# Cross attention's key sums on VectorE by reduction instead of on GpSimd by addition

**Trace summary.** One profiled execution on the slowest core, in us unless ns is written; L12 is line 12 of the kernel. 1 busy time (PEld: TensorE's weight loads), 2 busy tenths in 40 slices (PEclk: granted clock), 3 DMA queues, 4 the chain that ended last, 5 costly groups with the idle time before them and its releaser, 6 DMA issues. The chain is left out here.

```text
span 3320.1 us, 56193 instructions
## 1 busy us (share of the span) xinstructions
PE 3072.1 (93%) x17542; PEld 2679.7 (81%) x17542; DVE 2292.6 (69%) x3256; ACT 1778.5 (54%) x3312; POOL 1537.1 (46%) x1225
## 2 busy tenths in 40 slices
PE   7997989999999999998999899999998999997978
PEld 6766988888788888887888888888888888885867
DVE  4551158787777878787878787878787878784234
ACT  2332246666566666666656656566666656653321
POOL 0002225556555464646565646464646565543230
PEclk9998999999999999999999999999999999997989
DMA  1115410101011111111110101010101010103521
GB/s 58 30 31 189 146 63 9 53 19 45 26 38 31 32 31 32 32 37 29 34 50 14 51 12 51 12 51 12 51 15 51 12 54 11 32 9 107 188 86 44
DMA packets 206069, 156.44 MB, mean 47 GB/s; under 512 B 149872, under 2 KB 181088, under 8 KB 204592
## 3 DMA queue, kind: packets, MB, share of 16 engines
q1 hardware_dynamic: 196096, 132.78, 13.9%
q10 hardware_dynamic: 8832, 16.52, 1.3%
q0 software_dynamic: 816, 3.19, 0.2%
HBM read 113.92 MB, written 34.87 MB: 45 GB/s over the span
## 5 line engine op out<-in xcount | busy, mean ns | idle before, releaser
L820 POOL TENSOR_TENSOR ca_keysum<-ca_keysum,ca_weights 128x448 f32<-128x448 f32 (+1 forms) x704 | 943.9, 1341 | 58.4
L970 DVE TENSOR_TENSOR ca_weights_lo<-ca_weights,ca_weights_hi 128x448 fp32r<-128x448 f32 (+1 forms) x832 | 808.5, 985 | 23.6 <-ACT ca_weights_hi L877 22.7
L864 ACT ACTIVATE ca_weights<-ca_bank 128x448 f32<-128x448 f32 (+1 forms) x832 | 451.7, 544 | 548.7 <-POOL ca_keysum L820 265.0
L802 POOL TENSOR_TENSOR ca_q_lo<-ca_q_raw,ca_q_hi 128x448 fp32r<-128x448 f32 x64 | 97.0, 1516 | 1088.9 <-ACT ca_q_hi L841 1088.9
L945 DVE TENSOR_TENSOR ca_keymax<-ca_bank,ca_keymax 128x448 f32<-128x448 f32 (+1 forms) x704 | 435.2, 618 | 202.8 <-ACT ca_weights L864 192.0
L86 PE MATMUL ca_bank<-split_w_hi,split_ctx_hi 128*128 128x256 f32 (+1 forms) x1664 | 478.5, 288 | 7.8 <-DVE ca_keymax L945 7.8
L877 ACT ACTIVATE ca_weights_hi<-ca_weights 128x448 fp32r<-128x448 f32 (+1 forms) x832 | 455.2, 570 | 45.3 <-PE ca_out L88 35.1
L956 DVE TENSOR_TENSOR ca_weights<-ca_weights,ca_max_wide 128x1792 f32<-128x1792 f32 (+1 forms) x256 | 419.8, 1661 | 85.0 <-PE ca_max_wide L1090 85.0
L88 PE MATMUL ca_bank<-split_w_hi,split_ctx_lo 128*128 128x256 f32 (+1 forms) x1664 | 466.4, 280 | 0.0
L87 PE MATMUL ca_bank<-split_w_lo,split_ctx_hi 128*128 128x256 f32 (+1 forms) x1664 | 465.5, 280 | 0.0
L86 PE MATMUL ca_bank<-split_ctx_hi,split_w_hi 128*128 128x384 f32 (+1 forms) x1024 | 371.8, 363 | 89.9 <-DVE ca_keymax L945 80.2
(11 more groups left out here) (169 smaller groups left out, 5604.7 us busy)
## 6 DMA issues: line engine op xcount, KB each, us to landing
split_ctx_raw<-ctx SPq DMA_DIRECT2D x45, 768.0 KB, 5.6
qT<-qp_q_stage ACTq DMA_DIRECT2D x32, 448.0 KB, 2.5
ca_q_raw<-qT SPq DMA_DIRECT2D x64, 224.0 KB, 2.9
oT<-ca_out_stage SPq DMA_DIRECT2D x64, 224.0 KB, 2.8
oe_o_raw<-oT SPq DMA_DIRECT2D x32, 448.0 KB, 3.5
split_ctx_raw<-ctx SPq DMA_DIRECT2D x15, 696.0 KB, 4.7
qp_w_raw<-w_q SPq DMA_DIRECT2D x32, 256.0 KB, 2.7
oe_wo_raw<-w_o SPq DMA_DIRECT2D x32, 256.0 KB, 2.7
```

The costliest lines, as they stand in the source:

```text
L802: nc.gpsimd.tensor_tensor(qlo[:, b], qraw[:], qhi[:, b].bitcast(F32), ALU.subtract).then_inc(q_lo, 1)
L820: nc.gpsimd.tensor_tensor(su[0:w], su[0:w], pr[0:w, c], ALU.add).then_inc(sum_ok, 1)
L864: nc.scalar.activation(pr[0:w, c], bank[0:w, c % NBANK, 0:NQ], ACT.Copy).then_inc(s_out, 1)
L970: nc.vector.tensor_tensor(ptl[0:w, c % RING], pr[0:w, c], pth[0:w, c % RING].bitcast(F32), ALU.subtract).then_inc(lo_ok, 1)
```

**Timings so far.**

| what | value |
|---|---|
| time, median of 3 | 3322.64 us (3321.96 to 3323.66) |
| profiled execution's own time | 3321.86 us |
| its span in the profile | 3320.1 us |
| TensorE matmul busy | 3072.1 us, 93% |
| VectorE busy | 2292.6 us, 69% |
| ScalarE busy | 1778.5 us, 54% |
| GpSimd busy | 1537.1 us, 46% |
| 1200 to 1600 us: TensorE, VectorE, ScalarE, GpSimd | 372.94, 311.24, 247.39, 228.40 us |
| 1600 to 2000 us: the same | 380.84, 320.27, 245.02, 212.29 us |

**Reference program.**

```python
hidden_states = jnp.concatenate([context, latents], axis=1)
q = (latents @ Wq).reshape(b, q_len, N_KV_HEADS, N_GROUPS, HEAD_DIM)
k = (hidden_states @ Wk).reshape(b, kv_len, N_KV_HEADS, HEAD_DIM)
v = (hidden_states @ Wv).reshape(b, kv_len, N_KV_HEADS, HEAD_DIM)
scores = jnp.einsum('bqhgd,bkhd->bhgqk', q, k) * scale
attn = jax.nn.softmax(scores.astype(jnp.float32), axis=-1)
out = jnp.einsum('bhgqk,bkhd->bqhgd', attn, v)
```

**Patch.** The twelve additions of a head on GpSimd go. VectorE reduces chunks 0 to 7 over the chunk axis in one `tensor_reduce`, placed after the fourth low half of the second stretch, and at the end of the head chunks 8 to 11 in another one; two `tensor_tensor` additions then join the two results and the last chunk of 20 keys. The second result uses the tile of the maxima. ScalarE's wait before it overwrites a chunk, and TensorE's before it turns the sum, are counted in the four new steps.

```diff
--- before.py
+++ after.py
@@ -674,6 +674,8 @@
 NMAX = NCH - 1
 CX = NG * DC
 CHUNKS = NJ * NCH
+NSUM = 4
+SUM_AT = 2 * PART
 
 
 def group_chunks(g):
@@ -808,17 +810,6 @@
                     nc.gpsimd.tensor_tensor(clo[:, c, s], craw[:, g % 2, c, 0:GW[g]], chi[:, c, s].bitcast(F32),
                                             ALU.subtract).then_inc(c_lo, 1)
 
-            def sums(unit, j, part):
-                for c in PARTS[part]:
-                    w = CW[c]
-                    need(pool, exp_ok, unit, NJ * NPART, j * NPART + part + 1)
-                    if c == 1:
-                        need(pool, st_ps, unit, NJ, j)
-                        nc.gpsimd.tensor_tensor(su[:], pr[:, 0], pr[:, 1], ALU.add).then_inc(sum_ok, 1)
-                    elif c > 1:
-                        need(pool, sum_ok, unit, NJ * NMAX, j * NMAX + c - 1)
-                        nc.gpsimd.tensor_tensor(su[0:w], su[0:w], pr[0:w, c], ALU.add).then_inc(sum_ok, 1)
-
             def run(unit, first, last):
                 for j in range(NJ):
                     if j == NJ - 1 and not last:
@@ -826,10 +817,9 @@
                         low_ctx(unit, 3)
                     if not (last and j == NJ - 1):
                         low_queries(unit, j + 1)
-                    for part in range(NPART):
-                        sums(unit, j, part)
-                        if j == 2 and not last and part < 2:
-                            low_ctx(unit, part)
+                    if j == 2 and not last:
+                        low_ctx(unit, 0)
+                        low_ctx(unit, 1)
 
             low_queries((0, 0), 0)
             sequences(pool, run)
@@ -860,7 +850,7 @@
                 w = CW[c]
                 need(act, s_ps, unit, CHUNKS, j * NCH + c + 1)
                 need(act, lo_ok, unit, CHUNKS, (j - 1) * NCH + c + 1)
-                need(act, sum_ok, unit, NJ * NMAX, (j - 1) * NMAX + max(c, 1))
+                need(act, sum_ok, unit, NJ * NSUM, (j - 1) * NSUM + (1 if c < SUM_AT else 2 if c < NCH - 1 else NSUM))
                 nc.scalar.activation(pr[0:w, c], bank[0:w, c % NBANK, 0:NQ], ACT.Copy).then_inc(s_out, 1)
 
             def exponentials(unit, j, part):
@@ -970,6 +960,20 @@
                 nc.vector.tensor_tensor(ptl[0:w, c % RING], pr[0:w, c], pth[0:w, c % RING].bitcast(F32),
                                         ALU.subtract).then_inc(lo_ok, 1)
 
+            def first_sums(unit, j):
+                need(dve, exp_ok, unit, NJ * NPART, j * NPART + 2)
+                need(dve, st_ps, unit, NJ, j)
+                nc.vector.tensor_reduce(su[:], pr[:, 0:SUM_AT].rearrange("p c q -> p q c"), AX_X, ALU.add).then_inc(sum_ok, 1)
+
+            def last_sums(unit, j):
+                need(dve, exp_ok, unit, NJ * NPART, (j + 1) * NPART)
+                nc.vector.tensor_reduce(mx[:], pr[:, SUM_AT:NCH - 1].rearrange("p c q -> p q c"), AX_X, ALU.add).then_inc(sum_ok, 1)
+                need(dve, sum_ok, unit, NJ * NSUM, j * NSUM + 2)
+                nc.vector.tensor_tensor(su[:], su[:], mx[:], ALU.add).then_inc(sum_ok, 1)
+                need(dve, sum_ok, unit, NJ * NSUM, j * NSUM + 3)
+                w = CW[-1]
+                nc.vector.tensor_tensor(su[0:w], su[0:w], pr[0:w, NCH - 1], ALU.add).then_inc(sum_ok, 1)
+
             def divide(unit, j):
 
                 need(dve, sb_ps, unit, NJ, j)
@@ -1004,12 +1008,15 @@
                     divide(unit, j)
                 for n in range(RING):
                     low_weights(unit, j, n)
+                    if n == 3:
+                        first_sums(unit, j)
                     if j % 2 == 0:
                         kv((6 + n, 7 + n))
                     elif 5 + n < NK:
                         kv((5 + n, 6 + n))
                 if j % 2 == 0:
                     kv((6 + RING, NV))
+                last_sums(unit, j)
 
             def run(unit, first, last):
                 for j in range(NJ):
@@ -1097,7 +1104,7 @@
 
             def turn_sum(unit, j):
 
-                need(pe, sum_ok, unit, NJ * NMAX, j * NMAX)
+                need(pe, sum_ok, unit, NJ * NSUM, j * NSUM)
                 need(pe, acc_out, unit, NJ, j - 1)
                 for q in range(4):
                     last = nc.tensor.transpose(acc[0:PAIR, j % 2, q * P:(q + 1) * P], su[:, q * PAIR:(q + 1) * PAIR], idn[:])
```

**Effect.** Change in run time: +8.8%.

The kernel takes 3615.89 us (3612.12 to 3621.57) where it took 3323.15 us: 1.0879 times as long, 95% interval 1.0859 to 1.0898. That is 293 us slower; the forecast was 3180 us, with an upper end of 3400.

What follows compares the result with a forecast made beforehand. TensorE was taken to bound cross attention, with gaps opened by GpSimd. Some 200 to 250 us given back, less about 90 taken back, left a gain of roughly 140 us: 3180 us, within 3080 to 3400.

Steps and rivals of the forecast that it cites:

- What bounded the kernel before: In cross attention, TensorE bounds, busy 373 to 381 of every 400 us, with gaps in the stretches where scores are made.
- The drag of GpSimd: VectorE's 832 subtractions for low weights fall from 0.985 to 0.62 us without GpSimd's sums, giving back 304 us.
- The gain of the relief: On the path, the 265 us of waits and the VectorE-bound score stretch give back some 200 to 250 us.
- The price of the reductions: Per head on VectorE, at about 1.04 ns an element: 3.9 + 2.0 us, with two additions 7.1 us.
- the strongest other side: Reductions reading every 1792 bytes cost twice an element, 5.9 us more a head, about 3500 us; all slower outcomes 0.31.
- What the new work costs where it stands: First reduction falls where VectorE idles; work before the maxima and fuller VectorE queues take back about 90 us.
- A wait counted as gone: ScalarE's copy of the next scores waits 265.0 us for GpSimd's sums; removing the sums removes that wait.

**Why the prediction was wrong.**

The main cause: VectorE's two reductions read elements 1792 bytes apart, at 1.80 and 1.86 ns each instead of 1.08 and 1.12 ns. With the same counts read as neighbours they took 3.88 and 2.00 us in place of 6.45 and 3.33 us, and the kernel 3368.8 us in place of 3615.9: 247 us of a loss of 293.

The whole account, from three runs: relieving GpSimd with the reductions left out gave 3128.2 us, a gain of 195; the sums on VectorE at full speed took back 241 (3368.8); the steps took 247 more (3615.9). The forecast of 3180 us was 436 us too low: 247 of that are the steps, and the other 189 stand at the durations that were assumed.

- **What bounded the kernel before.** Said: TensorE, with gaps that GpSimd's sums and its drag on VectorE opened. It held. With the reductions left out the kernel took 0.9412 of the time before, with TensorE busy 95% of the span.
- **The drag of GpSimd.** Said: the 832 low halves of the weights fall from 0.985 to 0.62 us. They fell to 0.643. The Trainium skill, SBUF — State Buffer, section Who interferes with whom, says that a VectorE instruction with two inputs in SBUF contends with a GpSimd one that reads SBUF. The trace agrees: the instruction took 1.03 us beside GpSimd's additions and 0.60 to 0.62 us in a pause of GpSimd of 20 us.
- **The gain of the relief.** Said: 200 to 250 us. Measured: 195, with two additions a head still in it. Right mechanism, size just under the lower edge. GpSimd's sums were put at 944 us; that leaves out the first addition of each head, another 91.8 us.
- **The price of the reductions: the first step that failed.** It was taken at 1.04 ns an element from rows of instructions that read neighbours: 5.9 us a head, against 9.77. That the steps might cost was named as the strongest other side, with its size wrong: it was put at twice the price an element, 5.9 us more a head and a kernel of 3500 us, and it was 3.9 us more and 3616 us. The 44 us a head that this was reckoned with came near the 44.5 us that a head took on average in the changed kernel; but a head took 39.8 us before, so 44 us would have given nearly 3600 us and not 3500. The Trainium skill, Advanced Engine Details and Errata, section SBUF Cachelines, says that SBUF has lines of 16 bytes and that at least two hits in a line are needed to absorb the access latency. The runs agree: with 8 bytes between elements of four bytes the reduction took 3876 ns, the same as with neighbours; with 16 bytes the shorter one took 3359 ns, as with 1792 (3325). That rule made the slow case the likely one, and the prediction gave all slower outcomes together only 31%.
- **What the new work costs where it stands: the second step that failed.** Said: about 90 us taken back, since the first reduction falls where VectorE idles and TensorE has five chunks in hand. Measured at exactly the assumed durations: 241 us, a kernel 1.0137 times as long as before. VectorE does its work in the order of the program. In a head that makes keys it had hardly a gap at that place before, with five low halves one behind the other; in the changed kernel TensorE has four low halves in hand, not five chunks, and stands for the fifth behind the first reduction, 4.05 us in one head and 4.75 in another, and again for the seventh behind the second. A head that makes values does have gaps there, but the first reduction is longer than they are: TensorE's next scores wait for the last low halves of the values behind it, 134.3 us in all where it was 24.1 before, and 56.7 with neighbours. Moving the first reduction two low halves later left those gaps open and cost 112 us more, for the same work. Cutting it into pieces gave nothing back (3663.8 us). VectorE at 75% of the span looked as if it had room; the room was at other points of the head, mostly in the waits for scores, for keys and for the maxima, and no run placed a sum there.
- **A wait counted as gone.** Said: ScalarE's 265 us of waits for the sums go with GpSimd's additions. They became waits for the first reduction: 200.1 us in the changed kernel, up to 7.4 us at once, and 126.6 us with neighbours. In the heads looked at they and TensorE's wait for the fifth low half end within 0.6 us of each other, at the end of the same reduction, so what they cost by themselves stays open.
- **The clock, not reckoned with.** After the 4.05 us stop TensorE's matmuls of 448 columns went from starts 0.2 us apart to 0.37 us, with a granted clock of 0.69 over the 10 us from 1524 us on, a mix of the two levels, 2.4 and 1.2 GHz. Over the span the clock was 0.967 before, 0.985 with the reductions left out, 0.955 with neighbours and 0.937 in the change, and TensorE's busy time for the same matmuls was 3072, 2962, 3058 and 3115 us. So by the profiles some 96 of the 247 us between the runs without reductions and with neighbours are slower matmuls, and 57 of the 242 from there to the change; the rest is idle time. A microsecond added to the first reduction cost somewhat over one, 181 us for 164, and slower matmuls make 34 of them. No run held the clock fixed, so its share of the loss is not shown.

**What to carry to other kernels.**

Before a reduction over an outer axis is costed from other rows, look at the bytes between the elements it reads: for float32 in SBUF 8 bytes were free, and 16 and 1792 bytes both made each element cost 1.7 times as much. Work moved to an engine with a low busy share is free only as far as it lands in that engine's own waits, so read the gap in the timeline at the exact place of the new instruction, for each kind of iteration, rather than the share. Relieving an engine and loading another are two effects; a run that only relieves shows at once how much the load may cost.

**What the runs showed of the hardware that was not expected.**

- The step's cost jumps between 8 and 16 bytes and doesn't grow with the step: 3584 elements took 3876 ns at 4 and at 8 bytes and 6446 ns at 1792; 1792 elements took 2002 ns at 4 bytes, 3359 at 16 and 3325 at 1792.
- In 13 places of the changed kernel VectorE stood some 2.4 us, 31.6 us in all, that the profile puts down to issue and to no other engine, ahead of the first low half of a new head. They lie one in every four heads, about 179 us apart. With neighbours it was 33.2 us, with the reductions left out 1.5 us, so up to some 32 us of the 241 that the sums at full speed took back may be this and not the sums' own time. It may be the turn of the loop over the sequences, which runs 14 times, shown only where VectorE comes to it late; no run tested that.
